# The candidate gate's x2 product moved from attend to sage_third, double gate banks, and split sums in sage_first

**Profile.** The page is one execution under the profiler, slowest core; times in us unless marked ns, Lnnn a source line. Parts: engine busy times, 40 slices in busy tenths (PEclk is TensorE's granted clock), DMA queues, the critical chain, the costliest instruction groups (busy, mean ns, idle before and its releaser), DMA issues. The chain is left out here.

```text
span 5896.2 us, 104499 instructions
## 1 busy us (share of the span) xinstructions
PE 4786.1 (81%) x27114; PEld 3751.8 (64%) x27114; DVE 3866.7 (66%) x11812; ACT 2695.8 (46%) x6502; POOL 2984.4 (51%) x2957
## 2 busy tenths in 40 slices
PE   2207999666599998999999998778699999546887
PEld 1106888555488886777777776677565666326777
DVE  9905777576666664555555554788577777786666
ACT  0074444465622222222222222677566666694455
POOL 0007776677677754343433432777555555005776
PEclk9999999777799998999999998999899999657999
DMA  1097998445467764444444443777655555595554
GB/s 31 6 326 222 274 274 270 144 147 145 144 207 226 224 208 151 149 155 146 155 149 149 155 147 102 186 199 198 185 164 155 161 159 156 178 305 158 148 151 139
DMA packets 523170, 1024.15 MB, mean 174 GB/s; under 512 B 107887, under 2 KB 115094, under 8 KB 519962
## 3 DMA queue, kind: packets, MB, share of 16 engines
q1 hardware_dynamic: 423194, 803.47, 41.2%
q0 software_dynamic: 99840, 219.14, 16.2%
HBM read 686.75 MB, written 335.49 MB: 173 GB/s over the span
## 5 line engine op out<-in xcount | busy, mean ns | idle before, releaser
L649 POOL DMA_INDIRECT s_rows<-t_h,s_index x416 | 526.5, 1266 | 854.9 <-DVE s_index L642 753.5
L649 POOL DMA_INDIRECT g_rows<-t_x,g_index x416 | 415.3, 998 | 594.9 <-DVE g_index L642 485.5
L649 POOL DMA_INDIRECT at_rows<-t_m,at_index x416 | 433.6, 1042 | 407.1 <-DVE at_index L642 302.4
L649 POOL DMA_INDIRECT cb_rows<-t_x,cb_index x416 | 397.9, 956 | 465.5 <-DVE cb_index L642 342.7
L713 PE MATMUL bank<-s_onehot,s_rows 128*128 128x80 f32 (+9 forms) x2344 | 475.3, 356 | 129.4 <-DMA s_rows<-t_v,s_index 93.0
L713 PEld LDWEIGHTS bank<-s_onehot,s_rows 128*128 128x128 f32 x2344 | 407.9, 203 | 190.0 <-DVE s_onehot L677 52.1
L649 POOL DMA_INDIRECT s_rows<-t_v,s_index x416 | 400.9, 964 | 211.5 <-issue 124.1
L649 POOL DMA_INDIRECT s_rows<-t_x,s_index x416 | 403.4, 970 | 179.3 <-issue 121.4
L649 POOL DMA_INDIRECT g_rows<-t_h,g_index x416 | 402.3, 967 | 172.1 <-issue 124.7
L713 PE MATMUL bank<-g_onehot,g_rows 128*128 128x80 f32 (+9 forms) x1172 | 299.2, 420 | 196.8 <-DMA g_rows<-t_h,g_index 192.2
L1599 DVE TENSOR_TENSOR s_rout<-bank,s_x 128x512 f32<-128x512 f32 x98 | 67.8, 692 | 587.2 <-PE bank L1543 587.2
(11 more groups left out here) (308 smaller groups left out, 12601.2 us busy)
## 6 DMA issues: line engine op xcount, KB each, us to landing
s_scale<-inv_d SPq DMA_DIRECT2D x196, 256.0 KB
t_h<-s_hout SPq DMA_DIRECT2D x98, 512.0 KB
s_own<-t_h SPq DMA_DIRECT2D x98, 512.0 KB
t_m<-s_mout SPq DMA_DIRECT2D x98, 264.0 KB
at_own<-t_m SPq DMA_DIRECT2D x98, 264.0 KB
t_x<-sx_out SPq DMA_DIRECT2D x98, 256.0 KB
g_own<-t_x SPq DMA_DIRECT2D x98, 256.0 KB
g_scale<-dinv_d SPq DMA_DIRECT2D x98, 256.0 KB
```

Source lines behind the costliest of these rows:

```text
L649: pool.indirect_dma_start(out=self.rows[:, self.ring(q) + k, :], out_offset=None, in_=self.table[0:NPAD, :], in_offset=bass.IndirectOffset ...
```

**Old kernel.**

| what | value |
|---|---|
| median of 3 runs | 5894.18 us (5885.31 to 5894.61) |
| profiled execution: time / span | 5898.03 us / 5896.2 us |
| TensorE busy over the span | 4786.1 us (81%) |
| VectorE / ScalarE / GpSimd busy | 3866.7 / 2695.8 / 2984.4 us |
| gathers of sage_first (x416): busy, idle before them for "issue" | 403.4 us, 121.4 us |
| gathers of sage_third (x416): busy, idle before them for "issue" | 400.9 us, 124.1 us |
| the same, first and last start | 3638.9 and 4165.4 us |
| a copy of one 512-column bank on ScalarE | 0.6 us |
| TensorE's wait for at_mix in attend | 28.0 us |
| float32 pieces of the sums in a stage | 586 (1172 matmul records, two to a piece) |

**Task.**

```python
agg = segment_sum(h[src], dst, n) * inv_deg          # sage: every layer
h   = relu(h @ w_self + agg @ w_neigh + b)

messages   = (xs @ W_msg + b_msg) * att               # gated layer, x here is x2 below
aggregated = segment_sum(messages, dst, num_nodes)
gi = aggregated @ W_ih.T + b_ih
gh = x @ W_hh.T + b_hh
i_r, i_z, i_n = split(gi, 3);  h_r, h_z, h_n = split(gh, 3)
r = sigmoid(i_r + h_r);  z = sigmoid(i_z + h_z)
n = tanh(i_n + r * h_n)                               # h_n: the candidate gate's product with x
h_new = (1 - z) * n + z * x
```

**Patch.** In sage_first the sums are made from split rows: ScalarE gets the step that makes the high part, VectorE the subtraction that makes the low part. In sage_third TensorE also multiplies x2 by the candidate gate's part of W_hh, ScalarE copies the result out of bank 5 and it is stored as slabs in `hxt`; the transposes of x2 use bank 4 alone, and the order of TensorE's steps is changed. In attend that product is gone and its result is loaded, the two gate banks and the candidate's bank are doubled, and the gates' signal is given before the candidate's product.

```diff
--- before.py
+++ after.py
@@ -186,6 +186,7 @@
     r2 = dram("r2", (NPAD, D))
     x2t = dram("x2t", (T, P, GRP))
     hnt = dram("hnt", (T, P, GRP))
+    hxt = dram("hxt", (T, P, GRP))
 
     sums_by_width = {w: dram(f"sums_{w}", (NPAD + 2 * P, w)) for w in (D, MW, HID)}
     asks_d = dram("asks_d", (T, GRP))
@@ -1374,7 +1375,7 @@
 
         with ExitStack() as ctx:
             ph = Phase(ctx, "s1")
-            e = EdgeRows(ph, t_x1, D)
+            e = EdgeRows(ph, t_x1, D, split=True)
             own_rows, scale_row = ph.pair("own", [P, GRP]), ph.pair("scale", [P, GRP])
             xt, agg = ph.pair("xt", [P, GRP], n=4), ph.pair("agg", [P, GRP])
             owned = ph.sem("owned")
@@ -1441,7 +1442,7 @@
                         act.wait_ge(stored[q.u], q.n * 16)
                     act.activation(hout[q.u][:, :], pre[q.u][:, :], ACT.Relu).then_inc(relued, 1)
 
-                over_groups(act, [(2, turn), (6, relu)])
+                over_groups(act, [(2, turn), (6, relu), (0, lambda q: e.take_hi(act, q))])
 
             @block.vector
             def _(dve):
@@ -1467,7 +1468,7 @@
                                                  sb0_r[:, :, :].rearrange("p b f -> p (b f)"), ALU.add)
                     last.then_inc(biased, 1)
 
-                e.on_vector(dve, [(3, mean), (5, bias), (0, lambda q: e.prepare(dve, q))])
+                e.on_vector(dve, [(3, mean), (5, bias), (0, lambda q: e.prepare_split(dve, q))])
 
 
     def sage_second():
@@ -1629,6 +1630,7 @@
             scaled, weighted = ph.pair("scaled", [P, GRP]), ph.sem("weighted")
             agg, caught, flipped = ph.pair("agg", [P, GRP]), ph.sem("caught"), ph.sem("flipped")
             asks, st_a = ph.pair("asks", [P, BLK]), ph.sems("stored_a")
+            hx, st_h, noted, hidden = ph.pair("hx", [P, GRP]), ph.sems("stored_h"), ph.sem("noted"), ph.sem("hidden")
             block = ctx.enter_context(nc.Block())
 
             @block.gpsimd
@@ -1640,10 +1642,11 @@
                 over_groups(sp, [
                     (4, lambda q: load(sp, q, rest[q.u][:, :], group_of(r2, q.t), loaded[q.u], added)),
                     (11, lambda q: store(sp, q, slab_of(x2t, q.t), xt[q.u][:, :], held, st_x)),
+                    (13, lambda q: store(sp, q, slab_of(hxt, q.t), hx[q.u][:, :], noted, st_h)),
                     (13, lambda q: store(sp, q, group_of(t_m[0:NPAD, :], q.t), mout[q.u][:, :], biased, st_m)),
                     (13, lambda q: store(sp, q, asks_d[bass.ds(q.t, 1), :].rearrange("o (p b) -> (o p) b", b=BLK),
                                          asks[q.u][:, :], biased, st_a))])
-                all_stored(sp, st_x, st_m, st_a)
+                all_stored(sp, st_x, st_m, st_a, st_h)
 
             @block.tensor
             def _(pe):
@@ -1664,15 +1667,19 @@
 
                 def turn(q):
                     pe.wait_ge(ln.applied, q.t + 1)
-                    if not is_first(q.t):
-                        pe.wait_ge(held, q.t - 1)
+                    if not (isinstance(q.t, int) and q.t < 1):
+                        pe.wait_ge(held, q.t)
                     for b in range(BLK):
-                        last = pe.transpose(bank[4 + q.u][:, b * P:(b + 1) * P],
+                        last = pe.transpose(bank[4][:, b * P:(b + 1) * P],
                                             x2[q.u][:, b * D:(b + 1) * D], ident[:, :])
                     last.then_inc(turned, 1)
 
                 def message(q):
                     pe.wait_ge(held, q.t + 1)
+                    if not (isinstance(q.t, int) and q.t < 1):
+                        pe.wait_ge(noted, q.t)
+                    pe.matmul(bank[5][:, :], whh_s[:, 2 * P:3 * P], xt[q.u][:, :], start=True, stop=True)\
+                      .then_inc(hidden, 1)
                     if not (isinstance(q.t, int) and q.t < 1):
                         pe.wait_ge(biased, q.t)
                     for b in range(BLK):
@@ -1681,7 +1688,7 @@
                                          skip_group_check=True)
                     last.then_inc(timed, 1)
 
-                over_groups(pe, [(9, turn), (3, flip), (1, sums), (11, message)])
+                over_groups(pe, [(3, flip), (1, sums), (11, message), (9, turn)])
 
             @block.scalar
             def _(act):
@@ -1711,9 +1718,16 @@
                     if not is_first(q.t):
                         act.wait_ge(st_x[q.u], q.n * 16)
                         act.wait_ge(timed, q.t - 1)
-                    act.activation(xt[q.u][:, :], bank[4 + q.u][:, :], ACT.Copy).then_inc(held, 1)
-
-                over_groups(act, [(2, catch), (10, hold), (4, weight), (6, lambda q: ln.root(act, q)), (8, apply)])
+                    act.activation(xt[q.u][:, :], bank[4][:, :], ACT.Copy).then_inc(held, 1)
+
+                def note(q):
+                    act.wait_ge(hidden, q.t + 1)
+                    if not is_first(q.t):
+                        act.wait_ge(st_h[q.u], q.n * 16)
+                    act.activation(hx[q.u][:, :], bank[5][:, :], ACT.Copy).then_inc(noted, 1)
+
+                over_groups(act, [(2, catch), (12, note), (10, hold), (4, weight), (6, lambda q: ln.root(act, q)),
+                                  (8, apply)])
 
             @block.vector
             def _(dve):
@@ -1763,6 +1777,9 @@
             opens, weighed = ph.sem("opens"), ph.sem("weighed")
             gated, mailed, agged = ph.sem("gated"), ph.sem("mailed"), ph.sem("agged")
             crossed, opened, mixed, tanhed = ph.sem("crossed"), ph.sem("opened"), ph.sem("mixed"), ph.sem("tanhed")
+            hx, loaded_h = ph.pair("hx", [P, GRP], n=XS), ph.sems("loaded_h", XS)
+            joined = ph.sem("joined")
+            GATES = ((3, 4), (2, 7))
             link, link3, moved = ph.sem("link"), ph.sem("link3"), ph.sem("moved")
             stored = ph.sems("stored")
             block = ctx.enter_context(nc.Block())
@@ -1789,6 +1806,7 @@
                     s = q.d % XS
                     load(sp, q, x2[s][:, :], slab_of(x2t, q.t), loaded_x[s], moved, XS)
                     load(sp, q, own_rows[q.u][:, :], own_group(t_m, q.t), loaded_m[q.u], mailed)
+                    load(sp, q, hx[s][:, :], slab_of(hxt, q.t), loaded_h[s], mixed, XS)
 
                 over_groups(sp, [(0, load_asks), (3, loads),
                                  (10, lambda q: store(sp, q, slab_of(hnt, q.t), hn[q.u][:, :], moved, stored))],
@@ -1812,18 +1830,19 @@
                 def gates(q):
                     pe.wait_ge(agged, q.t + 1)
                     pe.wait_ge(loaded_x[q.d % XS], q.use(XS) * 16 + 16)
-                    if not (isinstance(q.t, int) and q.t < 1):
-                        pe.wait_ge(opened, q.t)
-                        pe.wait_ge(mixed, q.t)
+                    if not is_first(q.t):
+                        pe.wait_ge(opened, q.t - 1)
                     xq = x2[q.d % XS]
                     for g in range(2):
                         f = slice(g * P, (g + 1) * P)
-                        pe.matmul(bank[3 + g][:, :], wih_s[:, f], agg[q.u][:, :], start=True, stop=False)
-                        pe.matmul(bank[3 + g][:, :], whh_s[:, f], xq[:, :], start=False, stop=True)
-                    f = slice(2 * P, 3 * P)
-                    pe.matmul(bank[5][:, :], whh_s[:, f], xq[:, :], start=True, stop=True)
-                    pe.matmul(bank[6][:, :], wih_s[:, f], agg[q.u][:, :], start=True, stop=True)\
-                      .then_inc(crossed, 1)
+                        to = bank[GATES[q.u][g]]
+                        pe.matmul(to[:, :], wih_s[:, f], agg[q.u][:, :], start=True, stop=False)
+                        last = pe.matmul(to[:, :], whh_s[:, f], xq[:, :], start=False, stop=True)
+                    last.then_inc(crossed, 1)
+                    if not is_first(q.t):
+                        pe.wait_ge(mixed, q.t - 1)
+                    pe.matmul(bank[5 + q.u][:, :], wih_s[:, 2 * P:3 * P], agg[q.u][:, :], start=True, stop=True)\
+                      .then_inc(joined, 1)
 
                 over_groups(pe, [(5, gates), (3, sums)], XS)
 
@@ -1854,15 +1873,16 @@
                 def hold(q):
                     act.wait_ge(e.summed, q.t + 1)
                     if not is_first(q.t):
-                        act.wait_ge(crossed, q.t - 1)
+                        act.wait_ge(joined, q.t - 1)
                     act.activation(planes(agg[q.u]), nodes(bank[q.u]), ACT.Copy).then_inc(agged, 1)
 
                 def gate(q):
                     act.wait_ge(crossed, q.t + 1)
                     if not is_first(q.t):
                         act.wait_ge(moved, q.t - 1)
-                    act.activation(r[q.u][:, :], bank[3][:, :], ACT.Sigmoid, bias=brz_c[:, 0:1])
-                    act.activation(zg[q.u][:, :], bank[4][:, :], ACT.Sigmoid, bias=brz_c[:, 1:2])\
+                    a, b = GATES[q.u]
+                    act.activation(r[q.u][:, :], bank[a][:, :], ACT.Sigmoid, bias=brz_c[:, 0:1])
```

(7 more changed lines are left out.)

**Outcome.** Faster: a run takes 2.5% less time than it did.

The kernel after takes 5749.31 us (median of 4 runs), the kernel before 5891.73 us beside it: the ratio is 0.975, 95% interval 0.9727 to 0.9774. One of the four runs was slow (14166.65 us, granted clock 0.356) and stays out of the ratio; the other three took 5732.70, 5747.52 and 5751.10 us, so that by their middle one the kernel is 144.2 us faster, and by the median of all four 142.4. The profiled execution took 5751.1 us, its span is 5749.3 us.

A forecast was written before the change was run, and what follows sets the result against it. TensorE was taken to bound attend, GpSimd's gathers to limit sage_first and set sage_third. Attend -102, sage_first -45 and sage_third +20 make -127 us, so 5894 - 127 = 5767 us, 8 times in 10 within 5720 to 5820 us.

The forecast's parts named there:

- one product of 0.86 us less: In attend: TensorE, the busiest engine, loses one 512-column product in each of 98 groups, giving back 84 us.
- the wait for the mix: In attend: doubled gate banks and an earlier gates' signal drop most of TensorE's 28 us wait; attend totals -102 us.
- the split sums: In sage_first: 586 pieces become cheaper on TensorE, about 65 us less, leaving about 525 us; stage about 560 us, -45 us.
- the prices that the forecast names: In sage_first's sums: a float32 piece costs TensorE 0.37 us, a split piece 0.24 us.
- 524 us for gathers and gaps: In sage_first: GpSimd's 403 us of gathers and 121 us between them limit the gain.
- VectorE's new subtractions: In sage_first: 98 subtractions of about 0.75 us raise VectorE from 389 to about 460 us, still below the bound.
- sage_third pays about 20 us: In sage_third: GpSimd sets the stage at 525 us, TensorE barely fits at 523; steps sharing one bank cost +20 us.
- the extra slabs: The extra 256 KB written and read per group meet DMA engines at 0.72 and 0.52; given nothing.

**Why the time fell by 142 us, and where the prediction missed.**

The main cause is attend, which went from 872.6 to 745.4 us. Before, TensorE was busy 813 us of it, with every other engine below 600 us, and the change takes two things off TensorE's path. With the candidate product still in attend, doubling the gate banks and signalling the gates early took 44.3 us off the stage (828.3 us). Moving the product out on top of that took off another 82.9 us (745.4 us). The other way round, the move with the banks and signals left as they were takes 73.4 us off, and doubling them then 53.8. The second cause is sage_first, 32.5 us shorter, since its split sums take TensorE less time (with this part alone the kernel was 33.0 us faster). Paid for this were 10 to 15 us in sage_third, where leaving the product, its copy and its store out brought the stage from 587.5 to 573.0 us.

- The forecast said that TensorE bounds attend, and that one product of 0.86 us less in each of 98 groups gives back 84 us. With the gate banks doubled it gave back 82.9 us. With them single it gave 73.4, as the wait for the mix grew from 28.0 to 36.5 us.
- It said that the wait for the mix, 28 us in the profile, mostly goes, and put this at 18 us. The mechanism was right and the term too small: the wait went altogether, and it was worth 44.3 us. The wait stood ahead of 50 of the 98 groups' products, and it shows less than it costs, because the end of the last matmul ahead of it counts as busy: a shown wait of 0.42 us put the next product off by 0.61 us, and the product behind the wait took 0.07 to 0.08 us more. Over 50 waits that makes about 41 of the 44.3 us. This is the largest miss of the forecast, 25 us of attend.
- It said that in sage_first the split sums save TensorE 65 us, and that GpSimd's gathers then limit the stage to 560 us. The mechanism was right: with only the sums split, the kernel took 5857.8 us (-33), and the gathers ran without a stop. TensorE's saving came out near 59 us, 0.10 us a piece, although the prices that the forecast names, 0.37 and 0.24 us, make 76 us and not 65 with 586 pieces; its 65 fits 0.35 us, the price from start to start. The term that was mis-sized is the gathers: the forecast took 524 us for gathers and gaps from the kernel before, and they took 542, so the stage ended at 576 us. It saw VectorE's new subtractions as busy time with room to spare and did not see that they hold up GpSimd. With the subtraction replaced by a copy on ScalarE the gathers' mean fell from 1017 to 988 ns and the stage to 565 us; with a useless subtraction added to the old kernel it rose from 970 to 986 ns. The trace shows how: a gather that starts while VectorE is inside an operation with two inputs in SBUF ends 0.82 us after that operation, instead of 0.94 us after its own start. The subtraction held 33 gathers so, and the old multiplication by 1/degree 56 instead of 32; why it meets more gathers in the split stage was not tried.
- It said that sage_third pays about 20 us, because the fit is not perfect and a group's steps pass through one bank. The size was near, 16 us, and the reason half wrong: with the one bank and the new order but without the product the stage took 573.0 us, and 567 to 574 us in kernels that have it unchanged. TensorE's busy time rose by 59 us there (its mean granted clock rose too, from 0.91 to 0.95) and the stage by a quarter of that, since GpSimd's gathers set it. The gathers from first to last start took 534.7 us instead of 526.5, and 48 of them instead of 22 were held by VectorE's addition of two SBUF tiles (`s_z<-s_scaled,s_rest`; 15.0 us against 6.5), which explains the 8 us. The stretch behind the last gather took 52.8 us instead of 44.9.
- It gave the extra slabs nothing. That is borne out in attend: DMA engines went from 0.52 to 0.67, and what the move saved there was within 1.1 us of TensorE's own time. In sage_third no run separates the store from the product.

That the whole came within 18 us of the forecast is in part luck: attend gave 25 us more than forecast and sage_first 12.5 us less.

The Trainium skill, page "SBUF — State Buffer", section "Who interferes with whom", says that VectorE and GpSimd share a pair of SBUF ports, and that a VectorE operation with two inputs in SBUF contends with a GpSimd instruction that reads SBUF. The trace agrees: the 89 gathers that started beside such an operation ended 0.81 to 0.82 us after it, and with the subtraction removed or added the mean moved with it (988 against 1017 ns, 986 against 970). The same section takes it as inferred that such an operation does not hold up GpSimd in writing descriptors; no run here shows which part of a gather's work waited, but a gather that had started just before the operation was not held (0.94 us).

The Trainium skill, page "FP8 and Floating Point Precision", section "TensorE Precision Notes", says that true float32 takes four passes through the array. That a high and a low part, one record each, are cheaper than a float32 piece is what that rule leads to; the trace agrees in direction, with 1.18 against 1.62 us in the median for five pieces.

**What to carry to other kernels.**

Where one engine was busy over nine tenths of a stage, moving one of its steps to a neighbouring stage that another engine sets gave nearly the step's whole length (83 us saved for 10 to 15 paid), and the short waits of the bounding engine were worth about one and a half times what the profile shows as idle (44 us for 28, 54 us for 36.5). Check the stage that takes the step for the engine that really sets it, not for the busiest one's spare time. Before counting on a gather-bound stage as a floor, look for VectorE's operations with two inputs in SBUF, new and old, and for the gathers that start inside them: here they made the floor rise by 20 us. Look at the spread of such a group and not only at its mean.

**What the runs showed of the hardware.**

- A gather that GpSimd started while VectorE was inside an operation with two inputs in SBUF ended 0.81 to 0.82 us after that operation's end (89 of 89 in sage_first of the kernel after, 32 of 32 before). In those two kernels one that started ahead of the operation, or less than 0.05 us behind its start, took the usual 0.94 to 0.95 us, and so did one that started inside an operation with one of its inputs in PSUM (36 and 61 gathers, at most 0.95 us).
- A wait of TensorE in the middle of float32 products cost 0.61 and 0.67 us from start to start where 0.42 and 0.48 us were shown as idle.
- GpSimd's gathers, issued one after the other, took 970 ns in the mean beside the old VectorE work of sage_first and 986 ns with one two-input subtraction per group more; with that subtraction gone from the split stage they took 988 ns instead of 1017.
